# Merging low-rank expert weights four experts at a time, with a block-diagonal factor

### What does this kernel compute?

```
def _lora_in(xf, W, b, A, B):          # W [E,256,128], A [E,16,128], B [E,256,16]
    base = jnp.einsum('td,ehd->teh', xf, W)
    low = jnp.einsum('ter,ehr->teh', jnp.einsum('td,erd->ter', xf, A), B)
    return base + low + b

h1 = _lora_in(xf, W1, b1, A1, B1)
h3 = _lora_in(xf, W3, b3, A3, B3)
g = jax.nn.silu(h1) * h3
y_e = _lora_out(g, W2, b2, A2, B2)     # W2 [E,128,256], A2 [E,16,256], B2 [E,128,16]
y = jnp.einsum('te,ted->td', gates, y_e)
```

### What was edited?

A unit is now one matrix kind, one half of 128 columns (c) and one group of four experts (g), where it was one kind and one expert index in both groups and both halves. The 16-row products of a unit are replaced by one product of 128 rows and 512 columns: the left factor holds the A rows of four experts at partitions 0, 32, 64 and 96, and the right one, `bd`, holds the B rows of expert j in columns 128 j to 128 j + 127 and zeros elsewhere. It comes first in the bank, and the four products with the identity are added to it. `az`, `az2` and `bd` are cleared on GpSimd, and the transposed B rows are copied into `bd` in blocks of 32 partitions. The raw weights have two places instead of three, so W2 is loaded over W1 when the first four units are done.

```diff
-            wr = sb("wr", [P, 3, E1, 2, P])
+            wr = sb("wr", [P, 2, E1, 2, P])
...
-            bt = sb("bt", [P, 8, P])
+            bd = sb("bd", [P, 10, 4, P])
...
+            def merge_unit(s):
+
+                return s // 4, s // 2 % 2, s % 2
+
             def merged(s):
-                return aside[s % 3].rearrange("p (g c m) -> p g (c m)", g=2, c=2)
+                return aside[s % 3].rearrange("p (j m) -> p j m", j=4)
 
             def target(s, part):
-                return up1[:].rearrange("p (g j) k m -> p j g k m", j=4)[:, s % 4, :, 2 * (s // 4) + part, :]
+                kind, c, g = merge_unit(s)
+                return up1[:, 4 * g:4 * g + 4, 2 * kind + part, c * P:(c + 1) * P]
...
-                    sp.wait_ge(s_mz, 1)
+                    sp.wait_ge(s_mz, 3)
...
-                    sp.dma_start(wr[:, 2, :, :, :].rearrange("p e c m -> p e (c m)"),
-                                 W2.rearrange("e d i -> d e i")).then_inc(s_kl[2], 16)
...
+                    sp.wait_ge(s_mw, 4)
+                    sp.dma_start(wr[:, 0, :, :, :].rearrange("p e c m -> p e (c m)"),
+                                 W2.rearrange("e d i -> d e i")).then_inc(s_kl[2], 16)
...
-                    pool.memset(br[:], 0.0).then_inc(s_mz, 1)
+                    for buf in (br, az, az2, bd):
+                        pool.memset(buf[:], 0.0).then_inc(s_mz, 1)
...
                     def merge(s):
-                        kind, j = s // 4, s % 4
-                        rows = slice(32 * j, 32 * j + R)
-                        if s < 3:
-                            pe.wait_ge(s_btc, 3)
-                        elif s - 3 < 8:
+                        kind, c, g = merge_unit(s)
+                        pe.wait_ge(s_btc, 4 * (min(s, 2) + 1))
+                        if s >= 3 and s - 3 < 8:
                             pe.wait_ge(s_mlo, s - 2)
-                        else:
+                        elif s >= 3:
                             pe.wait_ge(s_mh, s - 2)
                         pe.wait_ge(s_kl[kind], 5 * 16)
-                        for m in range(4):
-                            g, c = m // 2, m % 2
-                            dst = aside[s % 3][:, m * P:(m + 1) * P]
-                            nc.tensor.matmul(dst, wr[:, kind, 4 * g + j, c, :], ident[:], start=True, stop=False)
-                            if kind < 2:
-                                a, b = az[rows, kind, g, :], bt[rows, 4 * kind + 2 * c + g, :]
-                            else:
-                                a, b = az2[rows, g, c * P:(c + 1) * P], bt2[rows, g, :]
-                            last = nc.tensor.matmul(dst, a, b, start=False, stop=True,
-                                                    tile_position=(rows.start, 0))
+                        a = az[:, kind, g, :] if kind < 2 else az2[:, g, c * P:(c + 1) * P]
+                        b = bd[:, 4 * kind + 2 * c + g if kind < 2 else 8 + g, :, :]
+                        nc.tensor.matmul(aside[s % 3], a, b.rearrange("p j m -> p (j m)"), start=True, stop=False)
+                        for j in range(4):
+                            last = nc.tensor.matmul(aside[s % 3][:, j * P:(j + 1) * P],
+                                                    wr[:, kind % 2, 4 * g + j, c, :], ident[:], start=False,
+                                                    stop=j == 3)
                         last.then_inc(s_mw, 1)
...
                     def store_b():
-                        for k in range(3):
+
+                        act.wait_ge(s_mz, 4)
+                        for k, units in enumerate((4, 4, 2)):
                             act.wait_ge(s_bt, k + 1)
-                            if k < 2:
-                                dst, src = bt[:, 4 * k:4 * k + 4, :].rearrange("p a b -> p (a b)"), aside[k]
-                            else:
-                                dst, src = bt2[:].rearrange("p a b -> p (a b)"), aside[k][:, 0:2 * P]
-                            nc.scalar.activation(dst, src, ACT.Copy).then_inc(s_btc, 1)
+                            for j in range(4):
+                                rows = slice(32 * j, 32 * j + 32)
+                                nc.scalar.activation(bd[rows, 4 * k:4 * k + units, j, :],
+                                                     aside[k][rows, 0:units * P].rearrange("p (u m) -> p u m", u=units),
+                                                     ACT.Copy).then_inc(s_btc, 1)
```

More of the change, by code:

```diff
@@ L1292, in two_block_kernel @@
         with scope[-1]:
+            qs = sb("qs", [P, 2, HALF, T], F32R)
             ex = sb("ex", [P, 2, HALF, 5 * T // 2])
-            qs = sb("qs", [P, 2, HALF, T], F32R)
             assert cursor[0] <= SECOND_WEIGHTS
-            move_to(FIRST_WEIGHTS)
-            wr = sb("wr", [P, 3, E1, 2, P])
+            move_to(FIRST_WEIGHTS + HALF * T * 4)
+            wr = sb("wr", [P, 2, E1, 2, P])
             br = sb("br", [P, 3, 2, E1, 32])
@@ L1300, in two_block_kernel @@
             az2 = sb("az2", [P, 2, 2 * P])
-            bt = sb("bt", [P, 8, P])
-            assert cursor[0] <= FIRST_WEIGHTS + 2 * HALF * 5 * T // 2 * 4
+            bd = sb("bd", [P, 10, 4, P])
+            assert cursor[0] <= SECOND_WEIGHTS
             move_to(AFTER_PREPARED)
@@ L1313, in two_block_kernel @@
             at = sb("at", [P, T])
-            move_to(OVER)
-            bt2 = sb("bt2", [P, 2, P])
             move_to(OVER + 4 * T)
@@ L1733, in store_b @@
                     def store_b():
-                        for k in range(3):
+                        act.wait_ge(s_mz, 4)
+                        for k, units in enumerate((4, 4, 2)):
                             act.wait_ge(s_bt, k + 1)
-                            if k < 2:
-                                dst, src = bt[:, 4 * k:4 * k + 4, :].rearrange("p a b -> p (a b)"), aside[k]
-                            else:
-                                dst, src = bt2[:].rearrange("p a b -> p (a b)"), aside[k][:, 0:2 * P]
-                            nc.scalar.activation(dst, src, ACT.Copy).then_inc(s_btc, 1)
+                            for j in range(4):
[3 more added lines that the diff above has]
+                                                     ACT.Copy).then_inc(s_btc, 1)
                     def merge_high(s):
                         act.wait_ge(s_mw, s + 1)
-                        pairs = down1[:].rearrange("p (g j) m -> p j g m", j=4)
-                        dst = target(s, 0) if s < 8 else pairs[:, s % 4, :, 0:2 * D]
+                        _, c, g = merge_unit(s)
+                        dst = target(s, 0) if s < 8 else down1[:, 4 * g:4 * g + 4, c * D:(c + 1) * D]
                         nc.scalar.activation(dst, merged(s), ACT.Copy).then_inc(s_mh, 1)
```

### What did one profiled run look like?

The page is one execution under the profiler, slowest core; times in us unless marked ns, Lnnn a source line. Parts: engine busy times, 40 slices in busy tenths (PEclk is TensorE's granted clock), DMA queues, the critical chain, the costliest instruction groups (busy, mean ns, idle before and its releaser), DMA issues. The chain is left out here.

```text
span 1102.2 us, 14282 instructions
## 1 busy us (share of the span) xinstructions
PE 830.3 (75%) x4770; PEld 634.6 (58%) x4770; DVE 612.9 (56%) x1678; ACT 438.5 (40%) x637; POOL 468.4 (42%) x549
## 2 busy tenths in 40 slices
PE   3556776749999986699857857677588987799960
PEld 3444544538888876566635535454355564689850
DVE  4866677735733545432067586866565561355662
ACT  3316667545444443311123413331424434566630
POOL 1667777514445765720007717760220000001775
PEclk9998878759999999675578778877878999899995
DMA  9951111113344544800001101210000000133552
GB/s 317 359 145 46 48 43 48 39 46 124 126 135 146 158 140 120 203 22 0 1 0 51 52 14 52 53 44 6 20 20 1 1 1 1 58 109 112 160 161 71
DMA packets 71363, 89.64 MB, mean 81 GB/s; under 512 B 25208, under 2 KB 39040, under 8 KB 71168
## 3 DMA queue, kind: packets, MB, share of 16 engines
q1 hardware_dynamic: 59008, 63.59, 18.3%
q0 software_dynamic: 12288, 25.19, 7.8%
HBM read 43.40 MB, written 45.35 MB: 81 GB/s over the span
## 5 line engine op out<-in xcount | busy, mean ns | idle before, releaser
L312 POOL DMA_INDIRECT x_rows<-xn,a_index x128 | 136.6, 1067 | 70.8 <-issue 38.4
L320 POOL DMA_INDIRECT z_got<-y_rows,b_index x64 | 62.8, 981 | 216.2 <-DMA y_rows<-e_yr 197.6
L312 POOL DMA_INDIRECT x_rows<-xn,b_index x64 | 62.3, 973 | 196.1 <-DVE b_index L266 178.1
L1055 PEld LDWEIGHTS e_p_y<-e_wd,e_g 128*128 128x128 f32 x1120 | 135.5, 191 | 5.6
L320 POOL DMA_INDIRECT got<-y_rows,a_index x128 | 122.8, 959 | 35.6 <-issue 33.5
L1055 PE MATMUL e_p_y<-e_wd,e_g 128*128 128x128 f32 x1120 | 135.9, 275 | 0.0
L1787 ACT ACTIVATE ex<-p_st 128x1280 f32<-128x1280 f32 x64 | 79.1, 1236 | 135.7 <-PE p_st L1622 135.7
L1894 DVE TENSOR_REDUCE mxs<-p_s 128x1 f32<-128x512 f32 (+3 forms) x256 | 107.3, 481 | 27.0 <-PE p_s L1589 26.3
L1620 PE MATMUL p_st<-qs,kz 128*128 128x256 f32 (+2 forms) x256 | 97.4, 467 | 6.1 <-ACT ex L1787 5.2
L1587 PE MATMUL p_s<-kz,qs 128*128 128x256 f32 (+2 forms) x256 | 93.6, 448 | 6.3 <-DVE mxs L1894 6.0
L1077 ACT ACTIVATE e_xh<-e_p_x 128x512 fp32r<-128x512 f32 x70 | 41.9, 599 | 137.7 <-PE e_p_x L1025 137.7
(11 more groups left out here) (334 smaller groups left out, 1788.0 us busy)
## 6 DMA issues: line engine op xcount, KB each, us to landing
e_xt<-x_rows SPq DMA_DIRECT2D x70, 256.0 KB, 2.9
y_rows<-e_yr SPq DMA_DIRECT2D x70, 256.0 KB, 2.1
x_rows<-zeros SPq DMA_DIRECT2D x1, 6144.0 KB, 21.9
x_rows<-zeros SPq DMA_DIRECT2D x1, 5888.0 KB, 19.9
xres<-in_L_attn_x_dram SPq DMA_DIRECT2D x8, 256.0 KB, 4.3
up<-in_L_ffn_w_dram SPq DMA_DIRECT2D x1, 2048.0 KB
x_rows<-xn,a_index POOLq DMA_INDIRECT x128
got<-y_rows,a_index POOLq DMA_INDIRECT x128, 2.5
```

Source lines behind the costliest of these rows:

```text
L312: pool.indirect_dma_start(out=x_rows, out_offset=bass.IndirectOffsetOnAxis(ap=r.index[:, k, kk:kk + 1], axis=0), in_=xn[:, k, :], in_offse ...
L320: pool.indirect_dma_start(out=dst, out_offset=None, in_=rows, in_offset=bass.IndirectOffsetOnAxis(ap=r.index[:, k, kk:kk + 1], axis=0)).th ...
L1055: last = nc.tensor.matmul(p_y[:, i % 2, j * P:(j + 1) * P], g[:, i % 2, c, j * P:(j + 1) * P], wd[:, i % DOWNS, c * D:(c + 1) * D], start= ...
```

### What were the times without the change?

| | before |
|---|---|
| median of 3 runs, us | 1106.62 (1103.68 to 1113.12) |
| the profiled execution's own time, us | 1103.95 |
| its span, us | 1102.2 |
| TensorE busy, whole span | 830.3 us (75%) |
| TensorE busy, 500 to 543 us | 42.57 of 43 us, granted clock 0.50 |
| VectorE and ScalarE busy, 500 to 543 us | 5.59 and 4.18 us |
| first and last start of a 16-row product | 470.25 and 542.21 us |
| last copy of a merged bank starts | 543.03 us |

### Faster or slower?

Change in run time: -3.8%.

| | before | after |
|---|---|---|
| median, us | 1107.78 (4 runs) | 1064.82 (4 runs, 1062.97 to 1069.75) |
| ratio to before, 95% interval | | 0.9616 (0.9563 to 0.967) |
| span of the profiled execution, us | 1102.2 | 1062.6 |
| GpSimd begins its first clear of the block | 436.58 | 436.17 |
| first product of the merging starts | 469.88 | 472.66 |

The 39.6 us between the spans lie in one place. From the first product of the merging to the first exponential the kernel took 76.2 us before and takes 34.7 us now, 41.5 less; the merging begins 2.8 us later; everything behind it takes the same time within 1 us. The medians lie further apart, 43.0 us, because the profiled execution of before (1103.95 us) was one of the shorter ones of its four.

The account below looks back on a forecast made before the run. TensorE was taken to set the pace while merging expert weights; three merges saving 1.5 us at full clock and nine saving 2.3 at half give 4.5 + 20.7 = 25 us, added work mostly hidden: 1081 us, between 1069 and 1095.

Parts of the forecast that it names:

- The mechanism of the pace: In the merges, alternating 16-row and 128-row products leaves weight loads uncovered; full-height narrow products should take 0.224 us each at full clock.
- the term for the nine units at half clock: Nine of the twelve merges stay at half clock, each falling from 5.8 to 3.5 us: 20.7 us saved together.
- its only sentence on the clock: Strongest counter-case: clock stays low longer in the attention, some 13 us given back, about 1107 us; within 1% had chance 0.08.
- the larger clears on GpSimd: Three larger clears before the merging, about 5.5 us, mostly hidden because they come long before the gathered rows are used.
- The twelve small copies: Twelve short ScalarE copies instead of three, 0.6 us per 512 elements, delay the first eviction by perhaps 2 us, partly absorbed.
- The late load of W2: W2 is loaded later than before, but still some 10 us ahead of its use.
- given back later: Counter-case: low clock lasts longer in the attention behind the merging, so the saving of some 13 us is lost, about 1107 us.

### Why was the prediction wrong in size?

**What it said.** The merging works in twelve units, each of four products of 128 rows and four of 16 in turns. The kernel gets faster because this alternation leaves weight loads uncovered: TensorE waits for a load instead of taking it beside the product before. With full-height products only, a unit falls from 3.3 to 1.8 us at full clock and from 5.8 to 3.5 at half; three units run at full clock and nine at half, so 4.5 + 20.7 = 25 us are saved, and the time is 1081 us. Measured: 1064.8 us, 43 us below before.

**The main cause.** Full-height products removed the changes of height inside a unit, and that had two effects. First, weight loads are covered again: a unit takes 1.75 us at full clock where it took 3.3. Second, TensorE's granted clock stays at 1.00 for the whole merging, where it stood at 0.50 from 483 to 543 us. Which of the two brought the clock back, the end of the alternation or the end of the short products, is taken up below. From the first merge product to the attention's first exponential the time went from 76.2 to 34.7 us, 41.5 less, which is all of the gain; the spans differ by 39.6 us, since the merging now begins 2.8 us later. A kernel whose wide product was issued three times over, so that a unit took 3.47 us, no less than before at full clock, still kept the full clock and had 53.6 us in that stretch. So at least 22.6 us of the 41.5 are the clock, and at most 18.9 (53.6 - 34.7) are the shorter units; 12 units at 1.57 us saved would make 18.8, less some 2 us of new waits (5.1 us in all where there were 3.0).

**The mechanism of the pace was right.** With the wide product replaced by four 128-wide products of 128 rows, in the alternating order of before, the kernel took 1066.4 us and a product 0.22 us. With the old 16-row products merely put behind the four identity products of the unit, a unit took 2.17 us at full clock and the kernel 1072.6 us. With 64-row products in the alternating order a product took 0.72 us at half clock, exactly as with 16 rows. So neither the number nor the width nor the 16 rows made the products slow, but the eight changes of height in a unit, at 0.19 us each at full clock. The traces show that this is a weight load: between equal heights it begins 0.11 us ahead of its product, at a change of height together with it, and it lasts 0.18 to 0.19 us. Every short product here also has a tile position, so no run tells the height from the position. The Trainium skill, "TensorE: Matmul & The Clock Gate", section "Step-by-step: what each phase is for", says that a weight load is pulled ahead of a running product when the row groups do not conflict or when it goes to the background buffer. The trace agrees on loads being covered between equal heights (0.112 us a record); between products of different height on overlapping rows they were not, a case of which that section does not speak.

**The step that failed** is the term for the nine units at half clock. The clock level of the trace before was carried over to the new kernel as if it belonged to the place in the program: 5.8 - 3.5 = 2.3 us a unit. In fact a unit fell from 5.8 to 1.75, 4.05 us. The nine units alone make 16 us more than the sum had, which is the distance from 1081 to 1065. That it comes out so exactly is in part luck: the later start, the new waits and the score products that also run faster now nearly cancel. The prediction had no case in which the clock rises; its only sentence on the clock feared the opposite.

**What holds the clock.** Two kernels differ only in the order inside a unit, both with 64-row second products and both starting the merging at half clock behind a wait of about 4 us. Alternating, the clock stayed at 0.50 for 82 us in which TensorE shows as busy for 79.66 us, and the kernel took 1120.7 us, 1.1% slower than before. Grouped, it rose to 1.00 within the second unit, fell once more for about 3 us, and the kernel took 1085.9 us. So the alternation is enough to keep a low clock low, whatever the busy share in the profile says. The Trainium skill, "TensorE: Matmul & The Clock Gate", section "What's actually happening", says that the throttled state is the default and that activity releases it. The runs agree only if an array that waits for weights counts as inactive, which none of them shows by itself; the profile's busy column counts it as busy. The alternation is not the only thing that goes with a low clock. What stays open is whether a low height by itself also counts: grouped 16-row products let the clock fall at 493 us and did not lift it in 15 us of unbroken work, grouped 64-row products lifted it, and no pair of runs here isolates that.

**The added work was under-counted, at small cost.** The prediction called the larger clears on GpSimd hidden, since the gathered rows that they delay are used much later. The clears are not hidden from VectorE: two four-element operations of the normalisation did not end until the 4.37 us clear of the block-diagonal buffer ended, and the merging started 2.8 us later. With that clear moved behind sixteen gathers they took 0.26 and 0.18 us again, the merging started 3.5 us earlier relative to the block's first clear, and the kernel took 1060.0 us; its ratio to before, 0.9587, is not clearly apart from the 0.9616 of the change itself. The twelve small copies that place the B rows took 6.46 us on ScalarE and cost TensorE one wait of 1.16 us, about as predicted. The late load of W2 was waited for nowhere. Nothing was given back later: the part behind the first exponential took 555.3 us for 556.1. In other runs, with that part unchanged, it took 557 to 563 us, so agreement within 1 us is more than a single execution can promise.

### What carries over to other kernels?

Where products of few rows stand between products of full height, look at the distance of their starts: 0.42 us for a product that takes 0.22 elsewhere was an uncovered weight load here. Padding the small factor with zeros to full height removed it. Grouping products of one height left two changes of eight, and with 16 rows it also lost the full clock halfway, so the kernel took 1072.6 us where padding gave 1064.8. When a change takes such standing time out of a stretch that runs at half clock, price the new kernel at both levels of the clock, since the stretch may change level as a whole; here that was more than half of the gain. And put large clears on GpSimd where VectorE has no short operation on the path, because a 4.4 us clear held two of 0.2 us until its end.

### What did the hardware show that was not expected?

- TensorE at 79.66 us busy of 82 kept a granted clock of 0.50, with heights of 128 and 64 rows alternating; the same products grouped had 1.00 from the second unit on, but for about 3 us behind a pause.
- A change of height costs the same with 64 rows as with 16: alternating, 0.72 us a product at half clock; grouped, 2.17 us a unit at full clock. Eight changes a unit cost 1.53 us at full clock (3.32 - 1.79), two cost 0.38 (2.17 - 1.79): 0.19 us each, the length of one weight load.
- The clock does not answer alike to like pauses: in the kernel whose large clear on GpSimd was moved it fell to half for about 3 us at 485 us behind a pause of 1.91 us, while the changed kernel had a pause of the same length at the same place in the program and kept 1.00.
- A copy of 32 partitions on ScalarE takes as long as one of 128: 0.588 us for 32 x 512 elements where 128 x 512 took 0.598, and twelve of them, eight of 512 and four of 256 elements, took 6.46 us.
